# Two graph convolutions and an encoder-processor-decoder graph network: the edge encoder moves from the first convolution's edge loop into the first edge block, and both convolutions run alike

## What was changed

`edge_loop` is split into `conv_loop` and `block_loop`.

- **Both convolutions** run as g2 did: 5 gathers per step, 63 fetch matmuls, three bf16 message parts. The sums are now 8 matmuls of 48 columns (the parts side by side) instead of 24 of 16, the copy and the store are 48 columns wide (192 KB a step; before 320 KB in g1 and 64 KB in g2), and the node parts add the three parts (three adds per group in conv1, two more per pair of groups in ne).
- **s0** has the edge encoder: features on SyncE (32 KB a step), the first layer's matmul, silu, second layer, sum of squares and scaled rows, each in a stage of its own (`E_PRE`, `E_LN`, `E_V`, `E_T` = 2, 3, 4, 5, the block's stages at 3, 5, 6, 8, 9). The encoder's rows stay in SBUF (the ring `RB`, turned into `s_z` by ACT), so `z_d` is neither written nor read. DVE's Newton steps work on both layer norms at once (16 columns). The sums are 8 f32 matmuls of 128 columns, the store is 512 KB a step. Block pre-activation has one PSUM bank instead of two, and `s_rT` has 2 buffers instead of 4. The scratch is the half `AG` of the array `NA`.
- **Node phases** take `NA` as two halves: ACT joins them (`cat`). `n0` sums 128 columns: a wider multiply and one more add for each group, a ring of 4 groups for the gathered rows, and `AG` starts with a product of counts and bias (which g1 did at its start).
- **Last rows**: E is 12 for 128 columns and 24 for 64 and 48, so the late gathers are 2 in conv1 (before 10), 2 in ne (2), 14 in n0 (6) and 2 in n1 (6).
- **Blanks**: at the start of g2 SyncE's queue also blanks 128 tiles of `seg128_d` (8.4 MB in runs of 256 bytes), between the blank of `seg64_d` and the loads of `g_dl`.

The diff, cut; the first `def pe` is that of `conv_loop`, the `dve`, `act` and `pe` behind it are those of `block_loop`. In `act` the lines shown stand ahead of the windows and the stores.

```diff
-            E = {80: 16, 64: 20, 16: 24}[F]
+            E = {128: 12, 64: 24, 48: 24}[F]
...
+                    if blank:
                         eng.dma_start(seg64_d[:, NT - 96:NT, :], bc(none_d.rearrange("w (o f) -> w o f", o=1), [128, 96, 64])
                                       ).then_inc(s_blank.sem, 16)
+                        eng.dma_start(seg128_d[:, NT - 128:NT, :].rearrange("w t (h f) -> w (t h) f", f=64),
+                                      bc(none_d.rearrange("w (o f) -> w o f", o=1), [128, 256, 64])).then_inc(s_blank.sem, 16)
...
                 def pe(eng):
...
+                            for s in range(G):
+                                t = SLOT_TILE[s]
+                                last = eng.matmul(psw[:, FS * t:FS * t + FS], P[k][:, s, :],
+                                                  Rp[k][:, s, :, :].rearrange("p n f -> p (n f)"), start=True, stop=True)
...
+            L_BW, L_PT, L_PRE, L_LN, L_SEG = (3, 5, 6, 8, 9) if enc else (2, 3, 4, 6, 8)
+            L_ST = L_SUM = L_SEG + 1
+            E_PRE, E_LN, E_V, E_T = 2, 3, 4, 5
+            L_DONE = L_SUM + 1 if enc else L_ST
+                pre, xs_ = ([ps[0], ps[0]], [ps[2], ps[2]]) if enc else (ps[0:2], ps[2:4])
...
                 def dve(eng):
...
+                        if enc and stage(j, L_SUM):
+                            k = (b - L_SUM) % 2
+                            done(eng, p_rt, j, L_SUM)
+                            landed(eng, s_ro, 1, i, b, L_SUM + 2)
+                            eng.scalar_tensor_tensor(out=rT[k][:, :], in0=ps[5][:, :], scalar=gct[1][:, 0:1], in1=zt[(b - L_SUM) % DZ][:, :],
+                                                     op0=ALU.mult, op1=ALU.add).then_inc(v_sum.sem, 1)
...
+                        if enc and stage(j, E_V):
+                            done(eng, a_sqe, j, E_V)
+                            eng.reduce_sum(ss[:, G:2 * G], sqe, axis=AX.X)
...
+                        if enc and stage(j, E_V):
+                            done(eng, p_seg, j, E_V + 8)
+                            scaled(RB[:, (b - E_V) % 8, :, :], pse[(b - E_V) % 2][:, :], yy[:, G:2 * G]).then_inc(v_lne.sem, 1)
...
                 def act(eng):
...
+                        if enc and stage(j, E_T):
+                            done(eng, p_zt, j, E_T)
+                            done(eng, v_sum, j, E_T + DZ)
+                            eng.activation(zt[(b - E_T) % DZ][:, :], ps[5][:, :], ACT.Copy, scale=gct[0][:, 0:1]).then_inc(a_zt.sem, 1)
...
                 def pe(eng):
...
+                        if enc and stage(j, E_T):
+                            done(eng, v_lne, j, E_T)
+                            done(eng, a_zt, j, E_T + 1)
+                            done(eng, v_sum, j, L_SUM)
+                            turned(ps[5], RB[:, (b - E_T) % 8, :, :].rearrange("p s f -> p (s f)")).then_inc(p_zt.sem, 1)
...
-        edge_loop("g1", 16, xs_d, seg80_d, mlp=(e_w1[0], 0), attr=True, zout=z_d, ew2=ew, counted=0)
+        conv_loop("g1", xs_d)
-        edge_loop("g2", 16, ys_d, seg16_d, ew2=ew, held=ys[:, :, :], xp=XP)
+        conv_loop("g2", ys_d, blank=True)
-        edge_loop("s0", 64, ta_d, seg64_d, mlp=(e_w1[1], 1), expand=True, zsrc=z_d, zw=zw[0], zout=e_d, counted=1)
+        block_loop("s0", 0, seg128_d)
-        edge_loop("s1", 64, ta_d, seg64_d, mlp=(e_w1[2], 2), expand=True, zsrc=e_d, zw=zw[1], counted=2)
+        block_loop("s1", 1, seg64_d)
```

More of the change, by code:

```diff
@@ L379, in build @@
         tables()
[L380 removed]
+        ahead = sbuf(ctx, "ahead", [128, 1536])
         cg = ctx.enter_context(ExitStack())
@@ L718, in many @@
                     return [sbuf(c, f"{tag}_{name}{b}", shape, dt) for b in range(n)]
-                def landings(name, n):
-                    return [Mark(c.enter_context(nc.semaphore(f"{tag}_{name}{b}"))) for b in range(n)]
-                columns = psw[:, 512:640] if expand else ps[4][:, 0:128]
-                L_DONE = L_SUM + 1 if mlp and zout is not None and not attr else L_ST
+                columns = ps[4][:, 0:128]
                 ix = many("ix", [128, G], I32, n=8)
                 gt = many("gt", [128, G, FG], n=8)
-                thin = near and not mlp
@@ L749, in edge_loop @@
-                if zout is not None:
-                    rT = many("rT", [128, 512], n=4)
-                if attr:
-                    zr = sbuf(c, f"{tag}_zr", [128, G, 64])
+                Oh, dl = many("Oh", [128, GN, XP * 128], BF16), many("dl", [128, 2 * XP * 128], F16)
+                part = [sbuf(c, f"{tag}_part{k}", [128, GN, FG, GL], BF16) for k in range(3)]
+                left = sbuf(c, f"{tag}_left", [128, GN, FG, GL])
+                own = sbuf(c, f"{tag}_sel", [128, XP, FG, GL])
@@ L792, in step @@
-                        if stage(j, 0) and held is not None and b % 2 == 0:
+                        if stage(j, 0) and b % 2 == 0:
                             h = (b // 2) % 2
@@ new lines, in layer, with turned @@
+                    def layer(out, h, w, b):
+                        for q in range(4):
+                            eng.matmul(out[:, 128 * q:128 * q + 128], h[:, 128 * q:128 * q + 128], w[:, :],
+                                       start=q == 0, stop=False, skip_group_check=True)
+                        return eng.matmul(out[:, :], ones67[32 * b:32 * b + 3, :], e_b1[b], start=False, stop=True,
+                                          skip_group_check=True)
+                    def turned(out, rows):
+                        for q in range(4):
+                            last = eng.matmul(out[:, 128 * q:128 * q + 128], rows[:, 128 * q:128 * q + 128], ident[:, :],
+                                              start=q == 0, stop=q == 3, is_transpose=True, skip_group_check=True)
+                        return last
@@ L1072, in pe @@
-                    drive(eng, step, L_SEG)
-                progs = {"gpsimd": pool, "vector": dve, "scalar": act, "tensor": pe}
-                if mlp or held is not None:
-                    progs["sync"] = sp
-                in_block(nc, progs)
-                for m in (v_p, p_seg, a_seg):
+                            if enc:
+                                done(eng, a_zt, j if stage(j, E_T) else NIST - 1 + E_T, E_T)
+                                done(eng, v_sum, j, L_SUM)
+                                turned(ps[5], R[k].rearrange("p s f -> p (s f)")).then_inc(p_rt.sem, 1)
@@ L1093, in edge_loop @@
-                for k in range(4 if zout is not None else 0):
-                    s_ro[k].passed(16 * turns(k, 4))
-                if attr:
-                    p_rt.passed(NIST)
-                    a_rt.passed(NIST)
-                if mlp and summed:
-                    p_rt.passed(NIST)
-                    v_sum.passed(NIST)
-                if ew2 is not None:
-                    v_msg.passed(NIST)
-                if near:
-                    v_tab.passed(1)
-                    for m in (p_u, v_red):
-                        m.passed(NIST)
+                    s_dl[k].passed(16 * ((NIT // 2 - k + 1) // 2))
@@ L1488, in go @@
                         W = 64 * m
+                        if s == 0 and not enc:
+                            eng.wait_ge(*n_in(n + 1))
+                            need(eng, n_t, n - 1)
+                            for h in range(2):
+                                last = eng.activation(cat[k][:, 0:m, 64 * h:64 * h + 64], NA[:, h, g:g + m, :], ACT.Copy)
+                            last.then_inc(n_cat.sem, 1)
                         if s == 1:
@@ L1543, in convolved @@
                             eng.wait_ge(*landed_group(i))
+                        for p in range(2, 0, -1):
+                            eng.tensor_tensor(av, av, agg[:, g:g + m, 16 * p:16 * p + 16], ALU.add)
+                            eng.drain()
                         eng.tensor_tensor(av, av, wide(dis[:, g:g + m]), ALU.mult)
```

631 lines of the change are left out of this document (360 added, 271 removed).

## The program it belongs to

```python
def _gcn_conv(x, row, col, edge_w, W, b, num_nodes):
    ...
    norm = dis[r] * ew * dis[c]
    xw = x @ W.T
    msg = xw[r] * norm[:, None]
    out = jax.ops.segment_sum(msg, c, num_segments=num_nodes)
    return out + b
...
...
n = _ln(_mlp(node_feat, node_enc_w0, node_enc_b0, node_enc_w1, node_enc_b1), node_enc_g, node_enc_beta)
e = _ln(_mlp(edge_feat, edge_enc_w0, edge_enc_b0, edge_enc_w1, edge_enc_b1), edge_enc_g, edge_enc_beta)
for s in range(2):
    ce = jnp.concatenate([e, n[senders], n[receivers]], axis=-1)
    e = e + _ln(_mlp(ce, edge_blk_w0[s], edge_blk_b0[s], edge_blk_w1[s], edge_blk_b1[s]), edge_blk_g[s], edge_blk_beta[s])
    agg = jax.ops.segment_sum(e.astype(jnp.float32), receivers, num_segments=num_nodes)
    cn = jnp.concatenate([n, agg.astype(n.dtype)], axis=-1)
    n = n + _ln(_mlp(cn, node_blk_w0[s], node_blk_b0[s], node_blk_w1[s], node_blk_b1[s]), node_blk_g[s], node_blk_beta[s])
return _mlp(n, dec_w0, dec_b0, dec_w1, dec_b1)
```

## The kernel as it stood

| stage | from | length, us | PE busy, us | DVE busy | POOL busy | PE clock | GB/s |
|---|---|---|---|---|---|---|---|
| g1 | 244.8 | 4060.7 | 3524 | 2008 | 3063 | 0.50 | 69 |
| conv1 | 4305.5 | 171.7 | 47 | 45 | 108 | 0.51 | 49 |
| g2 | 4477.2 | 2841.1 | 2736 | 2545 | 1948 | 0.99 | 30 |
| ne | 7318.3 | 221.0 | 121 | 151 | 99 | 0.60 | 43 |
| s0 | 7539.3 | 4079.0 | 2952 | 2354 | 3075 | 0.81 | 169 |
| n0 | 11618.3 | 199.5 | 116 | 136 | 104 | 0.71 | 70 |
| s1 | 11817.8 | 4070.8 | 2993 | 2106 | 3072 | 0.73 | 143 |
| n1, decoder | 15888.6 | 227.4 | 107 | 120 | 105 | 0.67 | 30 |

### One profiled run, no edit

The page is one execution under the profiler, slowest core; times in us unless marked ns, Lnnn a source line. Parts: engine busy times, 40 slices in busy tenths (PEclk is TensorE's granted clock), DMA queues, the critical chain, the costliest instruction groups (busy, mean ns, idle before and its releaser), DMA issues. The chain is left out here.

```text
span 16116.0 us, 333728 instructions
## 1 busy us (share of the span) xinstructions
PE 12602.6 (78%) x95144; PEld 10233.5 (63%) x95144; DVE 9628.8 (60%) x29955; ACT 3020.2 (19%) x5120; POOL 11677.0 (72%) x12296
## 2 busy tenths in 40 slices
PE   3888888888689999996777777777667777777775
PEld 2666666666489999994555555555545555565554
DVE  5444544544488888886555555555565555555555
ACT  1333333333200000001111111111121111111111
POOL 5777777777776666665777777777667777777775
PEclk5555555555599999996888888888777777777776
DMA  3222222222221111112556566555545555555552
GB/s 114 69 69 70 69 69 69 69 69 69 66 40 30 29 30 29 30 29 70 170 170 172 169 173 171 170 170 170 145 121 143 144 144 144 143 145 146 143 144 72
DMA packets 1973695, 1714.55 MB, mean 106 GB/s; under 512 B 1266475, under 2 KB 1436319, under 8 KB 1972431
## 3 DMA queue, kind: packets, MB, share of 16 engines
q10 hardware_dynamic: 939256, 958.97, 18.4%
q0 software_dynamic: 394560, 282.16, 10.8%
q1 hardware_dynamic: 639488, 469.70, 10.2%
HBM read 1096.56 MB, written 615.90 MB: 106 GB/s over the span
## 5 line engine op out<-in xcount | busy, mean ns | idle before, releaser
L814 POOL DMA_INDIRECT s_gt<-ta_d,s_ix x6448 | 6109.1, 947 | 2082.8 <-issue 1932.1
L814 POOL DMA_INDIRECT g_gt<-xs_d,g_ix x3224 | 3048.4, 946 | 1022.5 <-issue 982.4
L687 DVE TENSOR_TENSOR s_P<-psw,dlT 128x1024 f32<-128x1024 f32 x806 | 985.3, 1222 | 2842.2 <-PE psw L1057 2833.3
L1010 PE MATMUL pair<-g_part,g_Oh 128*128 128x224 bf16 x25389 | 2499.8, 259 | 100.8 <-DVE g_sel L846 63.8
L814 POOL DMA_INDIRECT g_gt<-ys_d,g_ix x2015 | 1924.5, 955 | 879.3 <-issue 507.7
L1010 PEld LDWEIGHTS pair<-g_part,g_Oh 128*128 128x128 bf16 x25389 | 2406.7, 98 | 129.6 <-issue 105.6
L1057 PEld LDWEIGHTS psw<-s_R,s_P 128*128 128x128 f32 x12896 | 1932.3, 228 | 629.6 <-issue 629.6
L1035 PE MATMUL pair<-ident,s_gt 128*128 128x128 f32 x3224 | 709.9, 360 | 2066.3 <-DMA s_gt<-ta_d,s_ix 2065.0
L1035 PEld LDWEIGHTS pair<-ident,s_gt 128*128 128x128 f32 x3224 | 460.9, 180 | 2300.4 <-issue 1337.9
L1057 PE MATMUL psw<-s_R,s_P 128*128 128x64 f32 x12896 | 1836.5, 305 | 2.1 <-DVE s_R L922 1.3
L1057 PEld LDWEIGHTS psw<-g_R,g_P 128*128 128x128 f32 x6448 | 1398.8, 329 | 607.4 <-issue 607.4
(11 more groups left out here) (333 smaller groups left out, 16270.1 us busy)
## 6 DMA issues: line engine op xcount, KB each, us to landing
s_dl<-dl_d SPq DMA_DIRECT2D x404, 512.0 KB
seg_d<-s_sg ACTq DMA_DIRECT2D x806, 256.0 KB
s_Bw<-tb_d ACTq DMA_DIRECT2D x3224, 48.0 KB
s_Bw<-tb_d SPq DMA_DIRECT2D x3224, 48.0 KB
seg_d<-g_sg ACTq DMA_DIRECT2D x403, 320.0 KB
z_d<-g_rT ACTq DMA_DIRECT2D x403, 256.0 KB
s_z<-z_d ACTq DMA_DIRECT2D x403, 256.0 KB
s_gt<-ta_d,s_ix POOLq DMA_INDIRECT x6448
```

Of the source, the lines that this page charges most:

```text
L687: return eng.tensor_tensor(P[:, :, :], bc(columns.rearrange("p (o e) -> p o e", o=1), [128, G, 128]), bc(dlT[:, bass.ds(j * G, G)].rearran ...
L814: eng.indirect_dma_start(out=gt[k][:, s, :], out_offset=None, in_=table[:, :], in_offset=bass.IndirectOffsetOnAxis(ap=ix[k][:, s:s + 1], a ...
L1010: last = eng.matmul(near_out(k, t), Oh[k][:, g, 128 * t:128 * t + 128], part[n][:, g, :, :].rearrange("p f l -> p (f l)"), start=g == 0 an ...
```

## On the chip

Change in run time: -7.4%.

The changed kernel takes **14919.7 us**, the median of four runs (14917.3 to 14931.1), against 16106.8 us for the kernel before, run beside it. The ratio of the runs is 0.9263, with a 95% interval of 0.925 to 0.9276. The forecast was 14941 us, in a range of 14,830 to 15,480, with a chance of 0.94 for faster.

A forecast was written before the change was run, and what follows sets the result against it. POOL's gathers were taken to bound g1 and s0, DVE g2. Terms -1223 (g1), +33 (g2), +25 (node phases), 0 (s0) sum to -1165: span 16116 to 14951, less 10 for the median, 14941 us; range 14,830 to 15,480.

The forecast's parts named there:

- The bound of g1 and its change: In g1 POOL's eight gathers, 9.99 us a step, set the time; with five gathers the stage changes by -1223 us.
- g2's step for g1's: g1 takes over g2's loop, bound by DVE at 6.91 us a step, making its stage 2838 us against 4061.
- Rival D: Both convolution loops gain from the shorter sums, to 6.6 us a step: -250 us, 14,690 us in all; chance 0.08.
- s0 at nothing: s0 takes up the encoder at 0 us, POOL staying the bound at 9.99 us a step; bounds -15 and +600.
- DVE near 80%: Sign that the forecast holds in s0: DVE busy near 80%, from 7.9 to 8.4 us a step.
- Rival C: TensorE stays at 1.2 GHz in s0: 17 us a step, +2820 us, 17,760 us in all; chance 0.06.
- Rival B: The store of edge rows, through two buffers, paces s0 at 11.1 us a step: +440, 15,380 us; chance 0.20.
- n1: Node phase n1: four fewer late gathers (-5) against ACT's copy in the last group's chain (+3), -2 us.
- s1: Stage s1: forecast to change by 0 us.
- n0: Node phase n0: eight more late gathers, wider DVE work, transposes and stores, +28 us.
- conv1 and ne: Node phases: conv1 -9 us with eight fewer late gathers, ne +8 us for DVE's two more adds per pair of groups.
- The low end of the range: The whole kernel at 14,830 us, said to be every bound on its low side and half of the -250 us gain.

The follow-up runs named there:

- g1_eight: The changed kernel with eight gathers a step in g1 instead of five, the three more into buffers nobody reads; 16240.5 us, ratio 1.0061.
- base_apart: The changed kernel with semaphore p_seg of the convolution loops counted from 100 instead of 0; 14987.6 us, ratio 0.9286.
- sums24: The changed kernel with the sums of both convolution loops again as 24 matmuls of 16 columns a step; 14931.4 us, ratio 0.9266.
- pe3_e_first: The changed kernel with s0's turning of encoder rows done four times and the e_d store issued first in SyncE's step; 15021.7 us, ratio 0.9324.
- pe_more3: The changed kernel with the turning of the encoder's rows in s0 done four times, twelve more matmuls a step; 15327.9 us, ratio 0.9496.
- cat_ahead: The changed kernel with the node phases' joining copies taken off the chain, none behind DVE in n1 and one in n0; 14919.4 us, ratio 0.9262.

## Afterwards

### Why the prediction was right

**The bound of g1 and its change** was the step that carried the number, and it was read rightly: POOL's eight gathers, shown by g1_eight. **g2's step for g1's** was right in kind, DVE waits for nobody, and too high by 0.08 us a step in g1 and 0.05 in g2. I took the earlier trace rows over whole, the 0.32 us of "issue" with it, and part of it was a register instruction of the old loop's semaphores, 10 to 19 us a loop by base_apart; the rest of the difference has no shown cause. Rival D, that the shorter sums would speed the loops, did not happen: sums24 puts at most 7 us a loop on them.

**s0 at nothing** was right. TensorE's step is 9.0 us from start to start at full clock against 9.05. DVE is busy 7.15 us a step and ACT 3.9 (4.1 forecast); the forecast's 7.9 to 8.4 for DVE had the gaps in it, and its sign "DVE near 80%" came out as 71%. POOL waited for nobody. Rival C did not come: a TensorE that is nearly full has few gaps, and the clock rose to 0.96. pe3_e_first, with 24 transposes in each step, ran at a clock of 1.00; the Trainium skill, "TensorE: Matmul & The Clock Gate", Part 4, holds that transposes don't count as activity in the same way, and in this work they did no harm. **Rival B** did not come either, but its loop is real and nearer the limit than the prediction's low end of 9.1 us: 9.6 us by pe_more3, 0.4 under POOL's step, where TensorE has 1.0. It is the nearest limit of s0; as soon as TensorE's part of it grows by 1.5 us, the loop paces the stage before TensorE does.

**Mis-sized terms.** n1: -2 forecast, +8 measured, as the copy into `cat` lies in the chain (cat_ahead). s1: 0 forecast, +8 measured; four of the last rows' gathers have only changed stage, from n1's start to s1's end, 4 x 1.25 = 5 us, and I had booked the gain in n1 without the loss in s1. In s0 the eight gathers fewer at its end (-10) are made up by a loop 5 us longer (first to last gather 4042.3 us against 4037.6) and a longer end, so that "0" is right only as a sum. n0 was right, 30 against 28, and conv1 and ne too.

**What was luck.** The terms miss in both directions: the two loops came out 51 us lower than forecast, n1 and s1 together 18 higher. The 10 us taken off because the span before was over the median did not recur, as the span after, 14918.7 us, is 1 us under its median. The total is off by 32 us by the spans and by 21 by the medians, and that it is so little is in part chance. The low end of the range doesn't follow from its own words either: every bound on its low side is 14,888, and with half of rival D's 250 us 14,763, not 14,830.

### What to carry to other kernels

Work that is moved into a stage whose bound is another engine costs nothing as long as each engine's own step and each loop through a ring stay under that bound; sum both, since here the loop through a ring of two (landing, add, turning, copy, issue), 9.6 us by estimate, was closer to POOL's 10 than the busiest other engine, 9.0. And an engine that works ahead through a ring hides that it is no longer the bound: what the engines behind it wait for, and the stage's end, show it. A blank or any large transfer goes on a queue with nothing urgent behind it. In a loop where two engines are both over 90% busy, look for one dependent instruction that an idle engine can do beside a longer one: it gave more (359 us) than its own 0.30 us a step with its gap, 806 x 0.30 = 242.
